# Four instead of two copies of the tiles in the third edge pass of a graph network kernel, in a new order of work

## The chip, the core and the metric

The kernel runs on one core of a Trainium2 chip. The metric is the device time of one launch in microseconds (us); lower is better. The core has five engines with an instruction queue each: TensorE (PE in the rows; PEld is its loading of weights), VectorE (DVE), ScalarE (ACT), GpSimd (POOL) and SyncE (SP). Each queue runs in order, the queues run beside each other, and they meet at semaphores. SP issues most loads, ACT issues the stores, POOL issues the gathers by index.

## What is computed

Two graph layers over 50000 nodes with 256 features and 12500 edges that are sorted by their target node. The third edge pass computes the messages of the second layer:

```python
polarity = jnp.clip(edge_attr[:, 0:1], 0.0, 1.0)
raw = edge_attr[:, 1:]
e = jax.nn.relu(raw @ W_e1.T + b_e1) @ W_e2.T + b_e2
gated = e * (polarity + 0.01)
edge_emb = gated @ W_le.T + b_le
msg = jax.nn.relu(x[src] + edge_emb)
aggr = jax.ops.segment_sum(msg, dst, num_segments=x.shape[0])
```

The rest of the second layer (`x + aggr`, two dense products with a layer norm between) is done by a later stage. The first layer has the two earlier edge passes and a dense stage.

## The kernel before

Six stages run one after the other, with a barrier between: `setup`, `edge0`, `edge1`, `dense1`, `edge2`, `dense2`. The change touches `edge2` alone. Edges are padded to 98 tiles of 128 and worked on in NB = 49 items (batches) of T = 2 tiles, that is 256 edges; KD = 2 is the number of 128-row halves of the 256 features.

What happens to one item in `edge2`, with the function, its engine and what it leaves:

- SP `load_idx` (indices of the source nodes, 4 KB), `load_raw` (two DMAs, attributes `raw` and the polarity broadcast over 65 partitions `pol`, 65 KB each), `load_line` (the target numbers of the batch, broadcast over 128 partitions, 128.5 KB).
- POOL `gather`: two indirect DMAs that fetch the rows of the source nodes into `xg`.
- DVE `scaled`: `rp = raw * pol` (L1096). ACT `rp_hi_` (L1059) and DVE `rp_lo_` (L1101) split it into a high and a low part for the products.
- PE `mlp1`: six products into `ps_r`. ACT `r_hi_` (L1064) and DVE `r_lo_` (L1105): relu and split. PE `mlp2`: four transposes of `xg` and 18 products into `ps_e`.
- ACT `message` (L1071): relu with bias into `mT`. DVE `keeps` (L1112): `keep = (line[1:] == line[:-1])`, which is 1 where the target node goes on. DVE `scan` (L1122): the running sum over equal targets, two scans that start from the end of the item before.
- PE `turn_back`: four transposes into `ps_a`; ACT `agg_` copies them out (L1077) and `store` writes them to `agg_tab` (L1082).

In the rows the prefixes of the three edge passes (`e0_`, `e1_`, `e2_`) all read `e_`, and buffer numbers are left out.

The order of the work on an engine is written by hand: `pipelined(engine, 49, [(stage, lag), ...])` goes through steps i = 0, 1, 2, ..., and in each step issues the listed stages in the order of the list, each for item i - lag. Four steps make one turn of a hardware loop. Steps before and after the loop are written out.

What may run ahead is set by the number of copies of a tile. `upto(k, u, b)` is the count that a semaphore has when item (this one - b) is done, so `wait_ge(keep_ok, upto(k, u, 2))` ahead of `load_line` waits until `keeps` of the item two before has read the same copy of `line`. `landed(...)` does the same for DMAs. All tiles of `edge2` have two copies; so `rp_hi_`, `rp_lo_` and `gather` wait for the end of `mlp2` of the item two before (`e_ps`).

Of the kernel before, what the change touches and what calls it, by code (L numbers as in the profile page):

```python
# [5 lines left out]
F32R = mybir.dt.float32r  # L6
I32 = mybir.dt.int32
# [3 lines left out]
P = 128  # L11
D = 256
HID = 512
FE = 64
KD = D // P
# [9 lines left out]
T = 2  # L25
# [8 lines left out]
class Signals:  # L34
# [10 lines left out]
    def ring(self, name, n):  # L45
        return [self.sem(f"{name}{u}") for u in range(n)] * (TURN[0] // n)
# [68 lines left out]
def landed(k, u, before=0, n=1, ring=2):  # L115


    value = TURN[0] // ring * k + u // ring - before + 1
    return 16 * n * (max(value, 0) if isinstance(k, int) else value)
# [821 lines left out]
def edge2(nc, A, W, cols, ident, idx_tab, pol_tab, x1_tab, agg_tab):  # L941
# [4 lines left out]
    with ctx:  # L946
        sb, ring, ps, S = tools(nc, ctx, "e2_")
        sem = S.sem
        idx = ring(2, "idx", [P, T, 4], I32)
        line = ring(2, "line", [P, BATCH + 1], I32)  # L950
        raw = ring(2, "raw", [FE + 1, BATCH])
        pol = ring(2, "pol", [FE + 1, BATCH])
        rp = ring(2, "rp", [FE + 1, BATCH])
        rp_r = [ring(2, "rp_hi", [FE + 1, BATCH], F32R), ring(2, "rp_lo", [FE + 1, BATCH], F32R)]
        r = [ring(2, "r_hi", [P, KD, BATCH], F32R), ring(2, "r_lo", [P, KD, BATCH], F32R)]
        xg = ring(2, "xg", [P, T, D])
        keep = ring(2, "keep", [P, BATCH])
        mT = ring(2, "mT", [P, KD, BATCH])
        sT = ring(2, "sT", [P, KD, BATCH])
        agg = ring(2, "agg", [P, T, D])  # L960
        ps_r = [ps("ps_r0"), ps("ps_r1")] * (TURN[0] // 2)
        ps_e = [ps("ps_e0"), ps("ps_e1")] * (TURN[0] // 2)
        ps_a = [ps("ps_a0"), ps("ps_a1")] * (TURN[0] // 2)

        idx_in, line_in, raw_in, xg_in, agg_out = (S.two(n) for n in (
            "idx_in", "line_in", "raw_in", "xg_in", "agg_out"))
        waited, line_ok, keep_ok, rp_ok, rp_hi, rp_lo, r_ps, r_hi, r_lo = (sem(n) for n in (
            "waited", "line_ok", "keep_ok", "rp_ok", "rp_hi", "rp_lo", "r_ps", "r_hi", "r_lo"))
        e_ps, m_ok, s_ok, a_ps, agg_ok = (sem(n) for n in ("e_ps", "m_ok", "s_ok", "a_ps", "agg_ok"))
# [3 lines left out]
        @block.sync  # L973
        def _(sp):
            def load_idx(k, u):
                sp.wait_ge(xg_in[u], landed(k, u, 1, T))
                sp.dma_start(idx[u][:], idx_tab[:, bass.ds((TURN[0] * k + u) * T * 4, T * 4)].rearrange(
                    "p (t n) -> p t n", n=4)).then_inc(idx_in[u], 16)

            def load_line(k, u):  # L980
                sp.wait_ge(keep_ok, upto(k, u, 2))
                sp.sem_inc(waited, 1)
                if item(k, u) == 0:
                    sp.wait_ge(line_ok, 1)
                    sp.dma_start(line[u][:, 1:], A["dst_line"][0:BATCH].unsqueeze(0).to_broadcast(
                        (P, BATCH))).then_inc(line_in[u], 16)
                else:
                    sp.dma_start(line[u][:], A["dst_line"][bass.ds((TURN[0] * k + u) * BATCH - 1, BATCH + 1)].unsqueeze(
                        0).to_broadcast((P, BATCH + 1))).then_inc(line_in[u], 16)

            def load_raw(k, u):
                sp.wait_ge(rp_ok, upto(k, u, 2))
                sp.dma_start(raw[u][:], A["edge_t"][:, bass.ds((TURN[0] * k + u) * BATCH, BATCH)]).then_inc(raw_in[u], 16)
                sp.dma_start(pol[u][:], pol_line[bass.ds((TURN[0] * k + u) * BATCH, BATCH)].unsqueeze(0).to_broadcast(
                    (FE + 1, BATCH))).then_inc(raw_in[u], 16)

            pipelined(sp, NB, [(load_raw, 0), (load_line, 1), (load_idx, 1)])

        @block.gpsimd
        def _(pool):  # L1000
            bound = pool.to_reg(NPAD - 1)

            def gather(k, u):
                pool.wait_ge(idx_in[u], landed(k, u))
                pool.wait_ge(e_ps, upto(k, u, 2))
                for t in range(T):
                    pool.sem_inc(waited, 1)
                    pool.indirect_dma_start(out=xg[u][:, t, :], out_offset=None, in_=x1_tab,
                                            in_offset=at(idx[u][:, t, 0:1]),
                                            bounds_check=bound, oob_is_err=False).then_inc(xg_in[u], 16)  # L1010

            pipelined(pool, NB, [(gather, 0)])

        @block.tensor
        def _(pe):
            def mlp1(k, u):
                pe.wait_ge(rp_hi, upto(k, u))
                pe.wait_ge(rp_lo, upto(k, u))
                pe.wait_ge(r_lo, upto(k, u, 2))
                for m in range(KD):  # L1020
                    final = product(pe, ps_r[u][:, m * BATCH:(m + 1) * BATCH],
                                    lambda s, _: W["we1"][s][:, 0, m * P:(m + 1) * P],
                                    lambda s, _: rp_r[s][u][:], 1)
                final.then_inc(r_ps, 1)

            def mlp2(k, u):
                pe.wait_ge(xg_in[u], landed(k, u, 0, T))
                pe.wait_ge(m_ok, upto(k, u, 2, KD))
                for m in range(KD):
                    for t in range(T):  # L1030
                        turned(pe, ps_e[u][:, m * BATCH + t * P:m * BATCH + (t + 1) * P],
                               xg[u][:, t, m * P:(m + 1) * P], ident[:], m == 0 and t == 0, False)
                pe.wait_ge(r_hi, upto(k, u))
                pe.wait_ge(r_lo, upto(k, u))
                for m in range(KD):
                    acc = ps_e[u][:, m * BATCH:(m + 1) * BATCH]
                    product(pe, acc, lambda s, _: W["bc"][s][:, 0, m * P:(m + 1) * P],
                            lambda s, _: rp_r[s][u][:], 1, fresh=False, skip=True)
                    final = product(pe, acc, lambda s, c: W["wc"][s][:, c, m * P:(m + 1) * P],
                                    lambda s, c: r[s][u][:, c, :], KD, fresh=False, skip=True)  # L1040
                final.then_inc(e_ps, 1)

            def turn_back(k, u):
                pe.wait_ge(s_ok, upto(k, u, 0, KD))
                pe.wait_ge(agg_ok, upto(k, u, 2))
                for t in range(T):
                    for c in range(KD):
                        final = turned(pe, ps_a[u][:, t * D + c * P:t * D + (c + 1) * P],
                                       sT[u][:, c, t * P:(t + 1) * P], ident[:], True, True)
                final.then_inc(a_ps, 1)  # L1050

            pipelined(pe, NB, [(mlp1, 0), (mlp2, 1), (turn_back, 2)])

        @block.scalar
        def _(act):
            def rp_hi_(k, u):
                act.wait_ge(rp_ok, upto(k, u))
                act.wait_ge(e_ps, upto(k, u, 2))
                act.activation(rp_r[0][u][:], rp[u][:], ACT.Identity).then_inc(rp_hi, 1)  # L1059

            def r_hi_(k, u):
# [4 lines left out]

            def message(k, u):
                act.wait_ge(e_ps, upto(k, u))
                act.wait_ge(s_ok, upto(k, u, 2, KD))
                for c in range(KD):  # L1070
                    act.activation(mT[u][:, c, :], ps_e[u][:, c * BATCH:(c + 1) * BATCH], ACT.Relu,  # L1071
                                   bias=cols["ble"][:, c:c + 1]).then_inc(m_ok, 1)
# [8 lines left out]
                act.wait_ge(agg_ok, upto(k, u))  # L1081
                act.dma_start(by_part(item_rows(agg_tab, k, u, BATCH)), agg[u][:]).then_inc(agg_out[u], 16)  # L1082

            pipelined(act, NB, [(message, 3), (r_hi_, 1), (rp_hi_, 0), (agg_, 4), (store, 4)])
            all_landed(act, agg_out, NB)

        @block.vector
        def _(dve):
# [1 line left out]
            dve.wait_ge(line_ok, 1)  # L1090

            def scaled(k, u):
                dve.wait_ge(raw_in[u], landed(k, u, 0, 2))
                dve.wait_ge(rp_lo, upto(k, u, 2))
                dve.wait_ge(rp_hi, upto(k, u, 2))
                dve.tensor_tensor(rp[u][:], raw[u][:], pol[u][:], ALU.mult).then_inc(rp_ok, 1)  # L1096

            def rp_lo_(k, u):
                dve.wait_ge(rp_hi, upto(k, u))
                dve.wait_ge(e_ps, upto(k, u, 2))  # L1100
                dve.tensor_tensor(rp_r[1][u][:], rp[u][:], fl(rp_r[0][u][:]), ALU.subtract).then_inc(rp_lo, 1)  # L1101

            def r_lo_(k, u):
# [3 lines left out]
                                         op1=ALU.subtract).then_inc(r_lo, 1)  # L1107

            def keeps(k, u):
                dve.wait_ge(line_in[u], landed(k, u))  # L1110
                dve.wait_ge(s_ok, upto(k, u, 2, KD))
                dve.tensor_tensor(keep[u][:], line[u][:, 1:], line[u][:, 0:BATCH],  # L1112
                                  ALU.is_equal).then_inc(keep_ok, 1)

            def scan(k, u):
                dve.wait_ge(keep_ok, upto(k, u))
                dve.wait_ge(m_ok, upto(k, u, 0, KD))
                dve.wait_ge(a_ps, upto(k, u, 2))
                dve.wait_ge(s_ok, upto(k, u, 1, KD))
                for c in range(KD):  # L1120
                    start = 0.0 if item(k, u) == 0 else sT[u - 1][:, c, BATCH - 1:BATCH]
                    dve.tensor_tensor_scan(out=sT[u][:, c, :], data0=keep[u][:], data1=mT[u][:, c, :],  # L1122
                                           initial=start, op0=ALU.mult, op1=ALU.add).then_inc(s_ok, 1)

            pipelined(dve, NB, [(scan, 4), (keeps, 2), (scaled, 0), (r_lo_, 2), (rp_lo_, 1)])


def dense2(nc, W, ones2, bias2, cols, ident, minus_half, slot_tab, x1_tab, agg_tab, out):
# [268 lines left out]
```

## Time and profile before

| | us |
|---|---|
| median of three runs | 3354.41 (3348.09 to 3359.18) |
| profiled execution, its own time | 3352.05 |
| its span, first to last instruction | 3350.3 |
| `edge2`: first load issued to last store issued | 2086.72 to 2336.82 |

The span of the profiled execution is 1.75 us shorter than its time, and its time is 2.36 us below the median. Over the whole span TensorE is busy 91%, VectorE 67%, ScalarE 50%, GpSimd 67%. In the page's 40 slices the slices of `edge2` are those in which TensorE falls to 7 or 8 tenths between two stages at 9. A matmul row gives the start and a modelled end, so consecutive matmuls overlap in the records; the distance from start to start is what one costs. The same holds for VectorE and ScalarE by some 0.08 us.

### The profile page before, as it was taken

What the parts mean: (1) busy time and instruction counts of PE and PEld (TensorE: products, weight loads), DVE (VectorE), ACT (ScalarE), POOL (GpSimd) and SP (SyncE); (2) the same over time, 40 slices, a digit from 0 to 9 for tenths busy, and PEclk for the clock granted to TensorE, in tenths of its full rate; (3) what the DMA queues carried; (4) which work ended last, traced back from release to release, by engine and by line L of the source; (5) the groups of instructions that cost most, each with busy time, mean ns of one, the idle gap of its engine ahead of it and who ended that gap; (6) DMA issues with size and microseconds to landing.
All of it is one profiled execution on the core that took longest, in us unless ns stands there. A gap on an engine that the chain in (4) does not pass through costs nothing. (4 is left out here: it accounts for less than half of the span.)

```text
span 3350.3 us, 71403 instructions
## 1 busy us (share of the span) xinstructions
PE 3049.2 (91%) x22455; PEld 2856.2 (85%) x22455; DVE 2253.5 (67%) x5385; ACT 1674.0 (50%) x2843; POOL 2234.1 (67%) x2266
## 2 busy tenths in 40 slices
PE   2777799979999999999999997887899999999997
PEld 2555799979999999999999997776799999999997
DVE  4878588846666666666666665565477777777776
ACT  0222233323333333333333333444588888888887
POOL 4776688757666666666666663443677777777774
PEclk7999899989999999999999999999899999999999
DMA  4777555557666666766666763555665556555553
GB/s 119 207 206 204 162 183 179 165 164 192 188 189 188 189 188 186 190 188 188 189 188 187 188 188 110 147 165 155 129 169 160 153 159 163 157 165 156 159 159 106
DMA packets 298987, 572.11 MB, mean 171 GB/s; under 512 B 94618, under 2 KB 172832, under 8 KB 298912
## 3 DMA queue, kind: packets, MB, share of 16 engines
q0 software_dynamic: 92512, 257.11, 33.2%
q1 hardware_dynamic: 124864, 147.06, 15.0%
q10 hardware_dynamic: 81536, 167.01, 13.5%
q8 instruction: 39, 0.64, 0.1%
q14 instruction: 36, 0.29, 0.0%
HBM read 403.50 MB, written 167.49 MB: 170 GB/s over the span
## 5 line engine op out<-in xcount | busy, mean ns | idle before, releaser
L875 ACT ACTIVATE d_hT_hi<-d_psH 128x512 fp32r<-128x512 f32 x392 | 234.4, 598 | 723.8 <-PE d_psH L153 723.8
L801 POOL DMA_INDIRECT d_pg<-p_tab,d_slot x392 | 401.1, 1023 | 204.5 <-issue 155.9
L1190 POOL DMA_INDIRECT f_ag<-agg_tab,f_slot x392 | 398.5, 1017 | 168.4 <-issue 154.2
L810 POOL DMA_INDIRECT d_qg<-q_tab,d_slot x392 | 407.9, 1040 | 119.5 <-issue 119.5
L150 PE MATMUL d_psZ<-w2r_hi,d_hT_hi 128*128 128x256 f32 x1568 | 394.0, 283 | 0.0
L151 PE MATMUL d_psZ<-w2r_lo,d_hT_hi 128*128 128x256 f32 x1568 | 393.7, 284 | 0.0
L904 DVE SCALAR_TENSOR_TENSOR d_hT_lo<-d_psH,d_hT_hi 128x512 fp32r<-128x512 f32 x392 | 270.1, 689 | 169.2 <-ACT d_hT_hi L875 169.1
L150 PE MATMUL d_psH<-d_xT_hi,w1r_hi 128*128 128x512 f32 x784 | 343.7, 438 | 0.0
L921 DVE TENSOR_TENSOR d_zs<-d_psZ,d_xb 128x512 f32<-128x512 f32 x196 | 135.6, 692 | 304.8 <-PE d_psZ L153 300.3
L151 PE MATMUL d_psH<-d_xT_lo,w1r_hi 128*128 128x512 f32 x784 | 309.8, 395 | 0.0
L151 PEld LDWEIGHTS d_psZ<-w2r_lo,d_hT_hi 128*128 128x128 f32 x1568 | 296.9, 189 | 8.1
L150 PEld LDWEIGHTS d_psZ<-w2r_hi,d_hT_hi 128*128 128x128 f32 x1568 | 295.9, 189 | 7.4
L1319 DVE TENSOR_TENSOR f_os<-f_psO,f_x 128x512 f32<-128x512 f32 x196 | 133.8, 683 | 193.8 <-PE f_psO L153 182.4
L153 PE MATMUL d_psZ<-w2r_hi,d_hT_lo 128*128 128x256 f32 x1568 | 252.4, 284 | 0.0
L1280 ACT ACTIVATE f_o<-f_os,f_o_shift,f_o_rs 128x256 f32<-128x256 f32 x392 | 203.9, 592 | 89.5 <-POOL f_o_shift L1202 89.5
L153 PE MATMUL d_psH<-d_xT_hi,w1r_lo 128*128 128x512 f32 x784 | 243.8, 392 | 0.0
L159 PE MATMUL d_psH<-ident,d_pg 128*128 128x128 f32 x1568 | 236.1, 273 | 7.0 <-DMA d_pg<-p_tab,d_slot 6.5
L1200 POOL TENSOR_TENSOR f_u_rs<-f_u_ve,minus_half 128x4 f32<-128x4 f32 x98 | 180.8, 1845 | 89.2 <-DVE f_u_ve L1343 89.2
L159 PEld LDWEIGHTS d_psH<-ident,d_pg 128*128 128x128 f32 x1568 | 190.1, 141 | 33.5 <-DMA d_pg<-p_tab,d_slot 6.9
L153 PEld LDWEIGHTS d_psZ<-w2r_hi,d_hT_lo 128*128 128x128 f32 x1568 | 214.8, 189 | 0.0
L882 ACT ACTIVATE d_x<-d_zs,d_shift,d_rs 128x256 f32<-128x256 f32 x392 | 202.8, 590 | 14.9 <-POOL d_shift L819 14.9
L817 POOL TENSOR_TENSOR d_rs<-d_ve,minus_half 128x4 f32<-128x4 f32 x98 | 102.2, 1043 | 156.0 <-DVE d_ve L935 155.9
(194 smaller groups left out, 9515.4 us busy)
## 6 DMA issues: line engine op xcount, KB each, us to landing
d_x<-in_x SPq DMA_DIRECT2D x98, 512.0 KB
x_tab<-d_x ACTq DMA_DIRECT2D x98, 512.0 KB, 4.1
f_x<-x_tab SPq DMA_DIRECT2D x98, 512.0 KB, 6.1
out_rows<-f_o ACTq DMA_DIRECT2D x98, 512.0 KB, 3.5
p_tab<-e_p ACTq DMA_DIRECT2D x49, 512.0 KB
e_line<-in_dst_line SPq DMA_DIRECT2D x144, 128.5 KB, 4.1
xT_tab<-e_xT ACTq DMA_DIRECT2D x49, 256.0 KB, 4.8
e_x<-xT_tab SPq DMA_DIRECT2D x49, 256.0 KB, 3.8
```

Source lines behind the costliest of these rows:

```text
L150: pe.matmul(ps, left(0, k), right(0, k), start=(fresh and k == 0), stop=False, skip_group_check=skip)
L151: pe.matmul(ps, left(0, k), right(1, k), start=False, stop=False, skip_group_check=skip)
L153: final = pe.matmul(ps, left(1, k), right(0, k), start=False, stop=(k == n_k - 1), skip_group_check=skip)
L159: return pe.matmul(ps, tile, ident, start=fresh, stop=closed, is_transpose=True, skip_group_check=True)
L801: pool.indirect_dma_start(out=pg[u][:, j, :], out_offset=None, in_=p1_tab, in_offset=at(slot[u][:, j:j + 1]), bounds_check=bound, oob_is_e ...
L810: pool.indirect_dma_start(out=qg[u][:, j, :], out_offset=None, in_=q2_tab, in_offset=at(slot[u][:, j:j + 1]), bounds_check=bound, oob_is_e ...
L875: act.activation(hT[0][u][:, m, :], psH[m % 2][:], ACT.Relu).then_inc(h_hi, 1)
L882: final = act.activation(x1[u][:, j, :], zs[u][:, j, :], ACT.Identity, bias=shift[u][:, j:j + 1], scale=rs[u][:, j:j + 1])
L904: dve.scalar_tensor_tensor(out=hT[1][u][:, m, :], in0=psH[m % 2][:], scalar=0.0, in1=fl(hT[0][u][:, m, :]), op0=ALU.max, op1=ALU.subtract) ...
L1190: pool.indirect_dma_start(out=ag[u][:, j, :], out_offset=None, in_=agg_tab, in_offset=at(slot[u][:, j:j + 1]), bounds_check=bound, oob_is_ ...
L1200: pool.tensor_tensor(rs[u][:], ve[u][:], minus_half[:], ALU.pow).then_inc(rooted[n], 1)
L1280: final = act.activation(result[u][:, j, :], total[u][:, j, :], ACT.Identity, bias=shift[u][:, j:j + 1], scale=rs[u][:, j:j + 1])
```

## The change

In `edge2` the tiles `idx`, `line`, `raw`, `pol`, `rp`, `rp_hi`, `rp_lo`, `xg`, `keep`, `mT` and `sT` get four copies; `r_hi`, `r_lo`, `agg` and the PSUM tiles keep two. The waits on the engines that hand these copies back go from two to four items back. And the five lists of order and lag are written anew:

```diff
-            pipelined(sp, NB, [(load_raw, 0), (load_line, 1), (load_idx, 1)])
+            pipelined(sp, NB, [(load_idx, 0), (load_raw, 0), (load_line, 2)])
...
-            pipelined(pe, NB, [(mlp1, 0), (mlp2, 1), (turn_back, 2)])
+            pipelined(pe, NB, [(turn_back, 7), (mlp1, 0), (mlp2, 1)])
...
-            pipelined(act, NB, [(message, 3), (r_hi_, 1), (rp_hi_, 0), (agg_, 4), (store, 4)])
+            pipelined(act, NB, [(message, 4), (rp_hi_, 0), (store, 9), (r_hi_, 2), (agg_, 8)])
...
-            pipelined(dve, NB, [(scan, 4), (keeps, 2), (scaled, 0), (r_lo_, 2), (rp_lo_, 1)])
+            pipelined(dve, NB, [(rp_lo_, 4), (scaled, 0), (r_lo_, 5), (keeps, 6), (scan, 8)])
```

The waits that change, by their kind:

```diff
             def load_line(k, u):
-                sp.wait_ge(keep_ok, upto(k, u, 2))
+                sp.wait_ge(keep_ok, upto(k, u, 4))
...
             def load_raw(k, u):
-                sp.wait_ge(rp_ok, upto(k, u, 2))
+                sp.wait_ge(rp_ok, upto(k, u, 4))
...
             def gather(k, u):
-                pool.wait_ge(idx_in[u], landed(k, u))
-                pool.wait_ge(e_ps, upto(k, u, 2))
+                pool.wait_ge(idx_in[u], landed(k, u, ring=4))
+                pool.wait_ge(e_ps, upto(k, u, 4))
...
             def rp_hi_(k, u):
                 act.wait_ge(rp_ok, upto(k, u))
-                act.wait_ge(e_ps, upto(k, u, 2))
+                act.wait_ge(e_ps, upto(k, u, 4))
...
             def scaled(k, u):
-                dve.wait_ge(raw_in[u], landed(k, u, 0, 2))
-                dve.wait_ge(rp_lo, upto(k, u, 2))
-                dve.wait_ge(rp_hi, upto(k, u, 2))
+                dve.wait_ge(raw_in[u], landed(k, u, 0, 2, ring=4))
+                dve.wait_ge(rp_lo, upto(k, u, 4))
+                dve.wait_ge(rp_hi, upto(k, u, 4))
...
             def keeps(k, u):
-                dve.wait_ge(line_in[u], landed(k, u))
-                dve.wait_ge(s_ok, upto(k, u, 2, KD))
+                dve.wait_ge(line_in[u], landed(k, u, ring=4))
+                dve.wait_ge(s_ok, upto(k, u, 4, KD))
```

SyncE, in the loop of `edge2`, as it stood before. The first rows end a turn's last step; the number at a tile's name is its copy. `line` goes out between the `pol` of one step and the `idx` of the same step.

```order
L993 DMA e2_raw0<-in_edge_t 65x256
L994 DMA e2_pol0<-pol_tab 65x256
L981 ISA
L988 ISA
L988 DMA e2_line1<-in_dst_line 128x257
L976 ISA
L977 ISA
L977 DMA e2_idx1<-idx_tab 128x8
L993 ISA
L993 DMA e2_raw1<-in_edge_t 65x256
L994 DMA e2_pol1<-pol_tab 65x256
```

The same place now:

```order
L993 DMA e2_raw0<-in_edge_t 65x256
L994 DMA e2_pol0<-pol_tab 65x256
L981 ISA
L988 ISA
L988 DMA e2_line2<-in_dst_line 128x257
L977 ISA
L977 DMA e2_idx1<-idx_tab 128x8
L992 REGISTER_ALU
L993 ISA
L993 DMA e2_raw1<-in_edge_t 65x256
L994 DMA e2_pol1<-pol_tab 65x256
```

What moved: the `line` that is loaded ahead of `raw1` and `pol1` is that of the item two before instead of one before, so it fills copy 2; `idx1` is that of the coming item.

VectorE, in the steps just ahead of its loop, before: `keeps` and `scaled` of a step stand side by side behind the scan.

```order
L1122 SCALAR_TENSOR_TENSOR e2_sT0<-e2_keep0,e2_sT1,e2_mT0 128x256 x2
L1112 TENSOR_TENSOR e2_keep0<-e2_line0 128x256
L1096 TENSOR_TENSOR e2_rp0<-e2_raw0,e2_pol0 65x256
L1105 SCALAR_TENSOR_TENSOR e2_r_lo0<-e2_ps_r0,e2_r_hi0 128x512
L1101 TENSOR_TENSOR e2_rp_lo1<-e2_rp1,e2_rp_hi1 65x256
L1122 SCALAR_TENSOR_TENSOR e2_sT1<-e2_keep1,e2_sT0,e2_mT1 128x256 x2
```

VectorE at the same place now:

```order
L1101 TENSOR_TENSOR e2_rp_lo2<-e2_rp2,e2_rp_hi2 65x256
L1096 TENSOR_TENSOR e2_rp2<-e2_raw2,e2_pol2 65x256
L1105 SCALAR_TENSOR_TENSOR e2_r_lo1<-e2_ps_r1,e2_r_hi1 128x512
L1112 TENSOR_TENSOR e2_keep0<-e2_line0 128x256
L1122 SCALAR_TENSOR_TENSOR e2_sT2<-e2_keep2,e2_sT1,e2_mT2 128x256 x2
L1101 TENSOR_TENSOR e2_rp_lo3<-e2_rp3,e2_rp_hi3 65x256
L1096 TENSOR_TENSOR e2_rp3<-e2_raw3,e2_pol3 65x256
```

What moved: `keeps` (L1112) stood ahead of `scaled` (L1096) in a step and two items behind it; now it stands behind `scaled` and `r_lo_`, six items behind.

## Rows read from the trace of the kernel before

**Rows 1.** Timeline of SP's queue, first load of `edge2`: start us, duration, operation

```profile
2086.72 0.35 SPq L993 DMA_DIRECT2D e_raw<-in_edge_t  x1
```

**Rows 2.** Timeline of ACT's queue, last store of `edge2`

```profile
2336.82 0.38 ACTq L1082 DMA_DIRECT2D agg_tab<-e_agg  x1
```

**Rows 3.** Windows: the loop of `edge2`: busy per engine, granted clock, DMA share, GB/s

```profile
2110.00:2330.00 220.00, 183.03 (x1453) 172.48 (x1451) 139.85 (x269) 101.69 (x228) 95.78 (x90) 0.99 0.59 162
```

**Rows 4.** Waits, 2100 to 2330 us: total us, times, longest

```profile
ACT e_rp_hi L1059 <- PE e_ps_e L153: 87.4, 45, 5.2
...
PEld e_ps_r L150 <- ACT e_rp_hi L1059: 34.7, 37, 1.3
```

**Rows 5.** Timeline of PE, one step: start, duration, operation, idle before

```profile
2191.76 0.38 PE L150 MATMUL e_ps_r<-e_rp_hi,we_hi 65*128 65x256 f32 x1 [1.05 <-DVE e_rp_lo L1101]
...
2192.56 0.60 PE L159 MATMUL e_ps_e<-ident,e_xg 128*128 128x128 f32 x4
...
2195.17 0.60 PE L159 MATMUL e_ps_a<-ident,e_sT 128*128 128x128 f32 x4
2196.40 0.36 PE L150 MATMUL e_ps_r<-e_rp_hi,we_hi 65*128 65x256 f32 x1 [0.63 <-ACT e_rp_hi L1059]
```

**Rows 6.** Timeline of ACT, the same step

```profile
2195.43 0.42 ACT L1059 ACTIVATE e_rp_hi<-e_rp 65x256 fp32r<-65x256 f32 x1 [2.06 <-PE e_ps_e L153]
```

**Rows 7.** Timeline of DVE, the same stretch

```profile
2190.17 0.41 DVE L1096 TENSOR_TENSOR e_rp<-e_raw,e_pol 65x256 f32<-65x256 f32 x1
2190.50 0.68 DVE L1105 SCALAR_TENSOR_TENSOR e_r_lo<-e_ps_r,e_r_hi 128x512 fp32r<-128x512 f32 x1
2191.10 0.41 DVE L1101 TENSOR_TENSOR e_rp_lo<-e_rp,e_rp_hi 65x256 fp32r<-65x256 f32 x1
2192.82 1.39 DVE L1122 TENSOR_TENSOR_SCAN e_sT<-e_keep,e_sT,e_mT 128x256 f32<-128x256 f32 x2 [1.31 <-ACT e_mT L1071]
2194.25 0.42 DVE L1112 TENSOR_TENSOR e_keep<-e_line 128x256 f32<-128x256 int32 x1
...
2195.88 0.42 DVE L1101 TENSOR_TENSOR e_rp_lo<-e_rp,e_rp_hi 65x256 fp32r<-65x256 f32 x1 [0.27 <-ACT e_rp_hi L1059]
```

**Rows 8.** SP's own waits, 2080 to 2345 us: total us, times, longest

```profile
SPq L982 <- DVE e_keep L1112: 83.7, 44, 4.5
```

**Rows 9.** Timeline of SP's queue, the same stretch

```profile
2194.91 0.36 SPq L988 DMA_DIRECT2D e_line<-in_dst_line  x1
2197.22 0.36 SPq L977 DMA_DIRECT2D e_idx<-idx_tab  x1
2198.12 0.34 SPq L993 DMA_DIRECT2D e_raw<-in_edge_t  x1
2198.56 0.33 SPq L994 DMA_DIRECT2D e_pol<-pol_tab  x1
```

**Rows 10.** Timeline of SP's queue in the loop of `edge1`

```profile
502.10 0.33 SPq L599 DMA_DIRECT2D e_line<-in_dst_line  x1
502.64 0.33 SPq L588 DMA_DIRECT2D e_idx<-idx_tab  x1
```

**Rows 11.** Timeline of SP's queue, loads in the head of `edge2`

```profile
2090.31 0.37 SPq L994 DMA_DIRECT2D e_pol<-pol_tab  x1
2090.80 0.35 SPq L988 DMA_DIRECT2D e_line<-in_dst_line  x1
...
2092.11 0.37 SPq L994 DMA_DIRECT2D e_pol<-pol_tab  x1
```

**Rows 12.** Timeline of DVE, third and fourth `scaled` of `edge2`

```profile
2092.65 0.42 DVE L1096 TENSOR_TENSOR e_rp<-e_raw,e_pol 65x256 f32<-65x256 f32 x1 [0.88 <-DMA e_pol<-pol_tab]
...
2094.60 0.42 DVE L1096 TENSOR_TENSOR e_rp<-e_raw,e_pol 65x256 f32<-65x256 f32 x1
```

**Rows 13.** DMA issues, `edge2` (2080 to 2345 us): KB each, median us to landing

```profile
f_slot<-slot_tab SPq DMA_DIRECT2D x4, 2.0 KB, 3.0
```

**Rows 14.** DMA issues, `edge1` (400 to 660 us)

```profile
e_line<-in_dst_line SPq DMA_DIRECT2D x38, 128.5 KB, 4.0
```

More of the change, by code:

```diff
@@ L948, in edge2 @@
         sem = S.sem
[L949 to L954, printed above, removed]
+        idx = ring(4, "idx", [P, T, 4], I32)
+        line = ring(4, "line", [P, BATCH + 1], I32)
+        raw = ring(4, "raw", [FE + 1, BATCH])
+        pol = ring(4, "pol", [FE + 1, BATCH])
+        rp = ring(4, "rp", [FE + 1, BATCH])
+        rp_r = [ring(4, "rp_hi", [FE + 1, BATCH], F32R), ring(4, "rp_lo", [FE + 1, BATCH], F32R)]
         r = [ring(2, "r_hi", [P, KD, BATCH], F32R), ring(2, "r_lo", [P, KD, BATCH], F32R)]
[L956 to L959, printed above, removed]
+        xg = ring(4, "xg", [P, T, D])
+        keep = ring(4, "keep", [P, BATCH])
+        mT = ring(4, "mT", [P, KD, BATCH])
+        sT = ring(4, "sT", [P, KD, BATCH])
         agg = ring(2, "agg", [P, T, D])
@@ L963, in edge2 @@
         ps_a = [ps("ps_a0"), ps("ps_a1")] * (TURN[0] // 2)
-        idx_in, line_in, raw_in, xg_in, agg_out = (S.two(n) for n in (
-            "idx_in", "line_in", "raw_in", "xg_in", "agg_out"))
+        idx_in, line_in, raw_in, xg_in = (S.ring(n, 4) for n in ("idx_in", "line_in", "raw_in", "xg_in"))
+        agg_out = S.two("agg_out")
         waited, line_ok, keep_ok, rp_ok, rp_hi, rp_lo, r_ps, r_hi, r_lo = (sem(n) for n in (
@@ L975, in load_idx @@
             def load_idx(k, u):
-                sp.wait_ge(xg_in[u], landed(k, u, 1, T))
+                sp.wait_ge(xg_in[u], landed(k, u, 1, T, ring=4))
                 sp.dma_start(idx[u][:], idx_tab[:, bass.ds((TURN[0] * k + u) * T * 4, T * 4)].rearrange(
@@ L1026, in mlp2 @@
             def mlp2(k, u):
-                pe.wait_ge(xg_in[u], landed(k, u, 0, T))
+                pe.wait_ge(xg_in[u], landed(k, u, 0, T, ring=4))
                 pe.wait_ge(m_ok, upto(k, u, 2, KD))
@@ L1068, in message @@
                 act.wait_ge(e_ps, upto(k, u))
-                act.wait_ge(s_ok, upto(k, u, 2, KD))
+                act.wait_ge(s_ok, upto(k, u, 4, KD))
                 for c in range(KD):
@@ L1099, in rp_lo_ @@
                 dve.wait_ge(rp_hi, upto(k, u))
-                dve.wait_ge(e_ps, upto(k, u, 2))
+                dve.wait_ge(e_ps, upto(k, u, 4))
                 dve.tensor_tensor(rp_r[1][u][:], rp[u][:], fl(rp_r[0][u][:]), ALU.subtract).then_inc(rp_lo, 1)
@@ L1117, in scan @@
                 dve.wait_ge(m_ok, upto(k, u, 0, KD))
-                dve.wait_ge(a_ps, upto(k, u, 2))
+                dve.wait_ge(a_ps, upto(k, u, 4))
                 dve.wait_ge(s_ok, upto(k, u, 1, KD))
```

## Prediction

> **What bounds the kernel now.** The change touches one stage, so I first found its stretch and then read the views of that stretch alone: windows, waits, one step of the timeline, and SyncE's queue.
>
> The stage lasts 2336.82 - 2086.72 = 250.1 us from first load to last store [rows 1, 2]. No engine is full: TensorE is busy 183 of 220 us, VectorE 140, ScalarE 102, GpSimd 96, the DMA engines 59% [rows 3]. So a circle of waits sets the pace, and the longest waits name it [rows 4]: ScalarE's `rp_hi_` waits 87.4 us for the end of `mlp2`, and TensorE's `mlp1` in turn for `rp_hi_`. In one step [rows 5 to 7]: `mlp1` starts at 2191.76, `mlp2` at 2192.56, `turn_back` at 2195.17; the end of `mlp2` releases `rp_hi_` at 2195.43, `rp_lo_` runs at 2195.88, and the next `mlp1` starts at 2196.40. That is 4.64 us from start to start, of which TensorE stands idle 0.63 (1.05 in the step before). The cause is that `rp_hi` and `rp_lo` have two copies: they can't be written before `mlp2` of the item two before has read them. The mean step is somewhat longer, about 4.8 us (the 250 us less a head of some 15, over 49 items), since one step in four carries the turn of the loops.
>
> **What the change takes away.** With four copies `rp_hi_`, `rp_lo_` and `gather` wait for `mlp2` of the item four before, which is over by a full step or more. The circle of 4.64 us is gone. TensorE's own work per step is 3.41 us (2191.76 to 2195.17) and `turn_back`, at most its 0.60: 4.0 us at most [rows 5]. VectorE's is 0.33 for `scaled`, 0.60 for `r_lo_`, 0.41 each for `rp_lo_` and `keeps` and 1.4 for the two scans: 3.2 us [rows 7]. `turn_back` seven behind, scans eight behind and stores nine behind only lengthen the run-out, priced below. Matmuls, vector instructions and bytes stay as many as they were; the longer written-out heads are executed once and I price them at nothing, with 1 us either way.
>
> **What the change adds: a circle through SyncE's queue.** This is the step on which the forecast rests. In step i SyncE now issues `idx`(i), `raw`(i), `pol`(i) and then `line`(i-2), and `load_line`(i-2) waits until `keeps` has read the copy of four items before, so for `keeps`(i-6). VectorE runs `keeps` six behind: `keeps`(i-6) stands in VectorE's own step i, behind `scaled`(i). Queued behind the waiting `load_line` on SyncE are `idx`(i+1), `raw`(i+1) and `pol`(i+1), and VectorE's `scaled`(i+1) waits for these two. So `raw` is never further ahead than one item, though it has four copies, and each step holds one whole DMA round trip: `keeps`(i-6), four DMAs issued, the landing of `pol`(i+1), `scaled`(i+1), `r_lo_`, `keeps`(i-5). Before, SyncE waited for `keeps` too, 83.7 us in all [rows 8], but that `keeps` (two behind, for the line one behind) stood in the step before, ahead of `scaled`, and `scaled` had its data a step earlier; it never waited in the loop.
>
> The sum of the circle:
> - `keeps` itself 0.42, from 2194.25 [rows 7];
> - from its end (2194.67) to the issue of `line` at 2194.91: 0.24 [rows 7, 9];
> - `line` to `idx`: 0.54, from the loop of the second pass [rows 10];
> - `idx` to `raw`: the one row here is a loop turn with 0.90 [rows 9]; an ordinary one I take at the same 0.54 [rows 10], and the turn's extra 0.36 once in four steps, 0.09;
> - `raw` to `pol`: 0.44 [rows 9];
> - issue of `pol` to the start of `scaled`: this is the unknown, 2.5, see below;
> - `scaled` to the start of `r_lo_` 0.33, `r_lo_` to the next instruction 0.60 [rows 7].
>
> Together 0.42 + 0.24 + 0.54 + 0.54 + 0.09 + 0.44 + 2.5 + 0.33 + 0.60 = 5.7 us per step. The scans (1.4) and `rp_lo_` (0.4) of VectorE lie inside the round trip (0.24 + 0.54 + 0.54 + 0.44 + 2.5 = 4.3 us) and cost nothing; so does TensorE's 4.0, and would still at a clock some tenths lower.
>
> The landing of `pol`: in the head of the stage `pol` issued at 2090.31 is used at 2092.65, and VectorE was waiting for it: 2.34 us. The next one, issued at 2092.11 behind a line, an index and a raw load as in the new circle, is used at 2094.60 without a wait, so 2.49 is its upper bound [rows 11, 12]. Those are in a stretch in which hardly any gathers ran. In or near the loaded stage a 2 KB load of slots lands after 3.0 us [rows 13], and a 128.5 KB line in the second pass after 4.0 [rows 14]. The bounds are therefore 2.34 and 4.0; I take 2.5, since the nearest row by size, queue and company is the 2.49 one, and the longer step leaves the DMA engines less loaded than now. The Trainium skill ("DMA: Bandwidth & Descriptors", section on the anatomy of one DMA) gives about 2.0 us fixed plus the bytes at 436 GB/s, for another issue path; by that estimate 65 KB take 2.15 us and the step would be 5.35. The same page's section on latency lets the memory's part grow from 0.2 to 2 us at high load, which speaks for the upper bound.
>
> **Head and end of the stage.** The circle holds from the step of `keeps`(0), step 6, on: 48 - 6 = 42 rounds lie between `scaled`(6) and `scaled`(48). Ahead of them: the fourth `scaled` came 7.9 us after the first load (2086.72 to 2094.60), and three more steps at about 3 us, paced by the gathers and their indices, make 17. Behind: TensorE still has 5.5 steps of 4.0 for the items that have passed `scaled`, 22 us, then message, scan, transposes, copy and issue of the last item, 4 us, and some of the ten late stores, whose two copies wait for landings, may come later still: 30, between 26 and 36. Sum: 17 + 42 x 5.7 + 30 = 286 us against 250.1. The stage gets 36 us longer, and nothing after the barrier can take it back. 3352.05 + 36 = 3388 in the profiled execution's terms, which is 2.4 below the median; I forecast **3390**.
>
> **Rivals.**
> 1. The change does what its copies allow: the loads run ahead and TensorE sets the pace. This needs `load_line`(i-2) to wait for something older than I read. For it: the 87.4 us of wait go, and four copies of all that is loaded are there. Against it: the two order listings show `line2` right ahead of `raw1`, and `keep0` behind `rp2`. Price: 17 + 42 x 4.1 + 30 = 219, 31 less: 3323. Here the Trainium skill's first page ("Trainium Kernel Development and Optimization", best practices) stands too, with its advice to buffer so that DMA overlaps with compute.
> 2. The circle is there, but the landing under the load of gathers and stores is like the line's 4.0 us: the step is 7.2, the stage 17 + 302 + 32 = 351, the time 3455. With the 3.0 of [rows 13] it is 6.2, 307 and 3411. It decides against me from a landing of about 3.3 us on.
> 3. The circle is shorter: issues as close as in the written-out head (`line` to `pol` 1.31 instead of 1.61, [rows 11]) and a landing of 2.34: 0.42 + 0.24 + 1.31 + 2.34 + 0.33 + 0.60 = 5.24, the stage 16 + 220 + 27 = 263, the time 3367. To come out at no change the step would have to be 4.82, that is a landing of 1.6 us, under every row.
>
> **How the numbers follow.** The circle at a step of 5.2 to 6.4 us (3365 to 3418): 0.73, my forecast among it. Slower than that by load: 0.12. The time within 0.3% (10 us; about what a measurement of this kernel can tell from no change): 0.04. Faster, rival 1: 0.11. The range 3365 to 3430 takes in the circle's own bounds and the 3.0 us landing with some room; it leaves out rival 1 and the 4.0 us landing. Faster 0.11, same 0.04, slower 0.85.
>
> **What would show it.** In the profile after, VectorE's longest wait in the stage should be `scaled` for the DMA of `pol`, about 2 us a step, some 40 times, where there was none in the loop; the waits of `rp_hi_` on `mlp2` should be gone; SyncE should wait for `keeps` and then issue four DMAs in a row, 1.6 us from `line` to `pol`; `scaled` should start every 5.7 us. TensorE should be busy near 70% in the stage. If `scaled` has no DMA wait and steps are near 4 us, my reading of the queue is wrong; if steps are 6 us or more with the right waits, only the landing was mis-sized.

## The result, and the profile after

The changed kernel takes 3413.28 us (median of 6 runs, 3412.10 to 3417.52), the kernel before 3355.86 us beside it (6 runs). The ratio is 1.0177, with a 95% interval of 1.0164 to 1.0189: slower by 57 us, where 36 us were forecast and the range ended at 3430. The profiled execution after has a span of 3410.3 us against 3350.3.

The stage carries the loss. Its first load is issued at 2090.24 us and its last store, the row below, at 2397.44: 307.2 us against 250.1 [rows 1, 2]. Its start at 2090.24 instead of 2086.72 is a difference of the unchanged stages ahead of it: over all kernels below this start lies between 2085.35 and 2093.20, save for the two that store more in the first stage.

Timeline of ScalarE's queue after, the last store:

```profile
2397.44 0.38 ACTq L1082 DMA_DIRECT2D agg_tab<-e_agg  x1
```

Windows after, the same 220 us stretch as in [rows 3] (busy us of TensorE, its weight loads, VectorE, ScalarE, GpSimd; granted clock; DMA share; GB/s):

```profile
2110.00:2330.00 220.00, 167.44 (x1152) 161.85 (x1152) 104.90 (x213) 75.73 (x180) 86.67 (x74) 0.86 0.46 127
```

Every engine does less in the same time, and the DMA engines are busy 46% instead of 59%: the stage waits for latencies. TensorE issues 1152 instructions (products and transposes) instead of 1453, and its granted clock, a mean of the two levels 1.2 and 2.4 GHz, fell from 0.99 to 0.86.

Waits after, 2110 to 2370 us (total us, times, longest):

```profile
ACT e_agg L1077 <- PE e_ps_a L159: 153.8, 38, 7.6
DVE e_rp L1096 <- DMA e_pol<-pol_tab: 123.3, 38, 5.3
POOL e_xg L1008 <- PE e_ps_e L153: 91.7, 32, 7.7
...
PE e_ps_e L150 <- DVE e_r_lo L1105: 60.4, 27, 3.5
```

The waits of [rows 4] (`rp_hi_` for the end of `mlp2`, `mlp1` for `rp_hi_`) are gone. In their place VectorE's `scaled` waits for the landing of `pol`, 123.3 us in 38 steps, where in the old loop it waited not once. TensorE now waits for `r_lo_`, which stands right behind `scaled` on VectorE, so that wait is handed on. The largest row, ScalarE for `turn_back`, is idle time of an engine with much room; it follows from the step and doesn't set it.

SyncE's own waits after, 2100 to 2370 us; [rows 8] is the first of these rows before:

```profile
SPq L982 <- DVE e_keep L1112: 165.7, 44, 5.1
SPq L977 <- DMA e_xg<-x_tab,e_idx: 3.9, 2, 2.2
```

One round of the circle, SyncE's queue:

```profile
2198.60 0.36 SPq L988 DMA_DIRECT2D e_line<-in_dst_line  x1
2199.16 0.36 SPq L977 DMA_DIRECT2D e_idx<-idx_tab  x1
2199.77 0.33 SPq L993 DMA_DIRECT2D e_raw<-in_edge_t  x1
2200.20 0.35 SPq L994 DMA_DIRECT2D e_pol<-pol_tab  x1
```

and VectorE in the step before and in the part that releases this `line`:

```profile
2191.48 0.42 DVE L1096 TENSOR_TENSOR e_rp<-e_raw,e_pol 65x256 f32<-65x256 f32 x1 [4.51 <-DMA e_pol<-pol_tab]
...
2194.06 0.40 DVE L1101 TENSOR_TENSOR e_rp_lo<-e_rp,e_rp_hi 65x256 fp32r<-65x256 f32 x1
2197.00 0.42 DVE L1096 TENSOR_TENSOR e_rp<-e_raw,e_pol 65x256 f32<-65x256 f32 x1 [2.55 <-DMA e_pol<-pol_tab]
2197.35 0.68 DVE L1105 SCALAR_TENSOR_TENSOR e_r_lo<-e_ps_r,e_r_hi 128x512 fp32r<-128x512 f32 x1
2197.95 0.41 DVE L1112 TENSOR_TENSOR e_keep<-e_line 128x256 f32<-128x256 int32 x1
```

`keeps` ends at 2198.36, `line` goes out 0.24 us later, and idx, raw and pol follow by 0.56, 0.61 and 0.43. VectorE has long done its scan and `rp_lo_` and stands idle until `pol` lands. It is so in every round: in all 42 the issue of `line` follows the end of `keeps` by 0.09 to 0.25 us, and `r_lo_` starts 0.34 to 0.49 us after `scaled`, so VectorE never waits for TensorE within the circle.

The mean step, from the seventh `scaled` to the last:

```profile
2107.29 0.42 DVE L1096 TENSOR_TENSOR e_rp<-e_raw,e_pol 65x256 f32<-65x256 f32 x1 [0.86 <-DMA e_pol<-pol_tab]
...
2365.23 0.42 DVE L1096 TENSOR_TENSOR e_rp<-e_raw,e_pol 65x256 f32<-65x256 f32 x1 [3.68 <-DMA e_pol<-pol_tab]
```

(2365.23 - 2107.29) / 42 = 6.14 us. From the issue of `pol` to the start of `scaled`, over the last 42 items, the mean is 2.84 us, but it is not one value: 2.1 to 2.4 in about half of the steps, up to 4.1 in others, so that steps of 5.5 us and of 6.5 to 7.5 us mostly alternate. "Landing" below means this mean. Most of the long ones fall where gathers stand around `pol`. For the `pol` of 2200.20 above, used 4.12 us later, GpSimd's queue has these:

```profile
2198.94 1.53 POOL L1008 DMA_INDIRECT e_xg<-x_tab,e_idx  x1 [0.31 <-issue]
2202.28 1.00 POOL L1008 DMA_INDIRECT e_xg<-x_tab,e_idx  x1 [1.81 <-PE e_ps_e L153]
```

The `pol` of the round before, issued at 2194.68 with no gather within 2.9 us of it, is used after 2.32.

### The profile page after: what moved, and what is told of

Read it like the earlier page. It is cut to its first block and busy times, and to the rows that moved or that the text cites. A ratio compares the mean times of both kernels' runs of the same rounds, so it can differ in the third digit from the quotient of the medians.

```text
span 3410.3 us, 71403 instructions
## 1 busy us (share of the span) xinstructions
PE 3078.8 (90%) x22455; PEld 2889.8 (85%) x22455; DVE 2246.5 (66%) x5385; ACT 1669.8 (49%) x2843; POOL 2247.6 (66%) x2266
## 5 line engine op out<-in xcount | busy, mean ns | idle before, releaser
L1008 POOL DMA_INDIRECT e_xg<-x_tab,e_idx x98 | 114.7, 1170 | 181.1 <-PE e_ps_e L153 91.7
## 6 DMA issues: line engine op xcount, KB each, us to landing
e_line<-in_dst_line SPq DMA_DIRECT2D x144, 128.5 KB
```

## The experiments

All kernels are the changed one with the edit shown; four of them leave out loads, gathers or parts of stores, and compute something else than the layer, to measure what these cost. "Step" is the mean from the seventh to the last `scaled` unless something else is said, "stage" the time from first load to last store, both from the profiled execution.

| kernel | median us | ratio to before (95%) | stage | step | landing |
|---|---|---|---|---|---|
| before | 3355.86 | | 250.1 | 4.87 | - |
| changed | 3413.28 | 1.0177 (1.0164 to 1.0189) | 307.2 | 6.14 | 2.84 |
| line four behind | 3358.69 | 1.0016 (1.0003 to 1.0030) | 251.5 | 4.89 | 2.89 |
| keeps ahead of scaled | 3373.17 | 1.0054 (1.0036 to 1.0072) | 264.1 | 5.13 | 2.93 |
| line four, idx three behind | 3307.86 | 0.9854 (0.9834 to 0.9873) | 201.2 | 3.73 | - |
| copies, old order | 3310.29 | 0.9868 (0.9847 to 0.9889) | 204.3 | 3.88 | - |
| copies, old order, new SyncE list | 3302.14 | 0.9849 (0.9825 to 0.9873) | 202.5 | 3.87 | - |
| raw ahead of idx | 3398.69 | 1.0135 (1.0114 to 1.0157) | 298.5 | 5.92 | 3.24 |
| four gathers | 3395.00 | 1.0121 (1.0094 to 1.0148) | 288.5 | 5.77 | 2.51 |
| small stores | not comparable | | 293.5 | 5.88 | 2.57 |
| four gathers, small stores | not comparable | | 288.0 | 5.74 | 2.45 |
| four lines | 3368.44 | 1.0057 (1.0038 to 1.0076) | 266.1 | 5.23 | 2.44 |

A dash stands where `scaled` doesn't wait for the load in the loop. For "line four behind" and "keeps ahead of scaled" it waits for `pol` in 32 and 38 of 43 steps, so their landings are in part upper bounds. The two kernels that are not comparable ran once each, with extra stores in the first stage; only their third edge pass is read. The ratios are of each kernel's own comparison; the kernel before had 3353.5 to 3356.2 us in these.

**Is it the circle? The line four behind.**

```diff
-            pipelined(sp, NB, [(load_idx, 0), (load_raw, 0), (load_line, 2)])
+            pipelined(sp, NB, [(load_idx, 0), (load_raw, 0), (load_line, 4)])
```

> The changed kernel with one number altered: SyncE issues the line of the item four before instead of two before, so that load_line waits for a keeps that VectorE ran two steps earlier. Circle theory (each step holds one round trip keeps, line, idx, raw, pol, scaled): the circle opens, scaled no longer waits for pol in the loop, the step falls from 6.14 us to 3.9 to 4.4 us, TensorE's pace, and the third edge pass shrinks from 307 us to 225 to 245 us: 3330 to 3350 us in all, faster than the kernel before. Rival: TensorE's low clock in the pass (0.86) and its two short bursts per twelve us come from the deep lags (scans eight behind, transposes seven behind), and they set the pace: then lags of the line do nothing and the time stays at 3400 to 3415 us.

55 us came back by one number, which the rival (deep lags and clock) had excluded. But 3358.7 is above the 3330 to 3350 that was expected, and the step is 4.89. SyncE's own waits in this kernel, 2100 to 2330 us, show what is left:

```profile
SPq L977 <- DMA e_xg<-x_tab,e_idx: 109.9, 38, 7.9
SPq L982 <- DVE e_keep L1112: 8.7, 4, 3.2
```

The wait for `keeps` is nearly gone, and `load_idx` has become what raw is queued behind: it waits until the gather of the item four before has landed. One round, GpSimd, SyncE and VectorE of this kernel:

```profile
2212.33 1.08 POOL L1008 DMA_INDIRECT e_xg<-x_tab,e_idx  x1 [1.99 <-PE e_ps_e L153]
2213.72 1.00 POOL L1008 DMA_INDIRECT e_xg<-x_tab,e_idx  x1 [0.30 <-issue]
```

```profile
2217.95 0.36 SPq L977 DMA_DIRECT2D e_idx<-idx_tab  x1
2218.55 0.33 SPq L993 DMA_DIRECT2D e_raw<-in_edge_t  x1
2218.98 0.33 SPq L994 DMA_DIRECT2D e_pol<-pol_tab  x1
```

```profile
2221.50 0.42 DVE L1096 TENSOR_TENSOR e_rp<-e_raw,e_pol 65x256 f32<-65x256 f32 x1 [0.68 <-DMA e_pol<-pol_tab]
2221.84 0.68 DVE L1105 SCALAR_TENSOR_TENSOR e_r_lo<-e_ps_r,e_r_hi 128x512 fp32r<-128x512 f32 x1
```

and then TensorE (the start of `mlp2`, and the `turn_back` behind it) and GpSimd:

```profile
2223.89 0.60 PE L159 MATMUL e_ps_e<-ident,e_xg 128*128 128x128 f32 x4
...
2226.47 0.60 PE L159 MATMUL e_ps_a<-ident,e_sT 128*128 128x128 f32 x4
```

```profile
2227.45 1.29 POOL L1008 DMA_INDIRECT e_xg<-x_tab,e_idx  x1 [1.19 <-PE e_ps_e L153]
```

The end of `mlp2`(i-7) releases the gather of item i-3; 5.62 us after its start `idx`(i+1) goes out, 3.55 us after that `scaled`(i+1) runs; `r_lo_`(i-4), 0.94 us with `scaled`, stands behind it and is needed by `mlp2`(i-4). That starts 1.45 us later, since `turn_back` and `mlp1` stand ahead of it on TensorE, takes 2.58, and 0.98 us after it the gather of item i starts. That is three items on in 15.12 us, 5.04 each. In the mean over 32 such rounds the stretches from gather to idx, to `scaled`, to the end of `r_lo_` and to the gather are 5.46, 4.02, 0.98 and 3.99 us, 14.45 or 4.82 an item. A second circle lay behind the first. How much of the last stretch is TensorE's other work, in part at the lower clock (0.96 in the mean of 2130 to 2330 us), was not tested.

**The place of `keeps`.**

```diff
-            pipelined(dve, NB, [(rp_lo_, 4), (scaled, 0), (r_lo_, 5), (keeps, 6), (scan, 8)])
+            pipelined(dve, NB, [(rp_lo_, 4), (keeps, 6), (scaled, 0), (r_lo_, 5), (scan, 8)])
```

> The changed kernel with VectorE's keeps, still six items behind, moved ahead of scaled in its list (rp_lo, keeps, scaled, r_lo, scan); SyncE's list is the changed one. Circle theory: the round trip keeps, line, idx, raw, pol, scaled no longer closes within one step, since keeps doesn't stand behind scaled; it needs two steps, 3.7 us each. What is left is the second circle over gather and idx, 4.9 us a step: 3350 to 3365 us, as with the line four behind. Rival (the six items of lag of keeps or the company of the loads cost the time, not the place): 3400 us or more.

3373 us and a step of 5.13: 40 of the 57 us go by moving one instruction past two others at the same lag. The time is 8 us above what was expected; both waits of SyncE are there now (2120 to 2270 us, SyncE's own waits):

```profile
SPq L977 <- DMA e_xg<-x_tab,e_idx: 52.0, 20, 4.3
SPq L982 <- DVE e_keep L1112: 29.5, 17, 3.0
```

**Both circles open.** The line goes four items behind and the index three, and raw and pol are issued first in the step:

```diff
-            pipelined(sp, NB, [(load_idx, 0), (load_raw, 0), (load_line, 2)])
+            pipelined(sp, NB, [(load_raw, 0), (load_line, 4), (load_idx, 3)])
```

> The changed kernel with SyncE's list as raw and pol of this item, the line of the item four before, the index of the item three before. With the line alone four behind, 4.89 us a step were left and SyncE waited 109.9 us for landed gathers ahead of idx: a second circle over three steps, mlp2 of an item, gather, its landing, idx, raw, pol, scaled, r_lo, mlp2. Two-circle theory: with idx three behind, the gather that it waits for is seven items old, both circles are open, TensorE sets the pace at 3.8 to 4.1 us a step as with the copies in the old order (3.88), and the deep lags only add some 10 us of run-out: 3315 to 3330 us. Rival: the two copies of agg, whose stores ScalarE waits for with the messages queued behind, are a third circle over two steps: 4.3 us or more a step, 3335 us or more.

The time is below the expected stretch: 3307.9 us, 1.5% faster than the kernel before. Windows, 2130 to 2250 us, first of the changed kernel, then of this one:

```profile
2130.00:2250.00 120.00, 90.62 (x610) 87.52 (x608) 58.67 (x119) 39.94 (x96) 45.41 (x40) 0.84 0.46 125
```

```profile
2130.00:2250.00 120.00, 120.00 (x1033) 120.00 (x1033) 98.78 (x195) 67.58 (x160) 67.80 (x65) 1.00 0.73 214
```

TensorE is busy throughout, at a granted clock of 1.00. The step is (2262.75 - 2132.35) / 35 = 3.73 us, from the starts of `scaled`. A third circle through the stores did not show. All the deep lags of the change and its lists on TensorE, ScalarE and VectorE are still in this kernel, so these as such cost nothing beyond head and run-out; the step is even 0.14 us shorter than in the old order below.

**The copies without the new order.** All lists as before, the copies and waits as changed. The change had rewritten these four; GpSimd's list, `[(gather, 0)]`, is the same in every kernel:

```diff
-            pipelined(sp, NB, [(load_idx, 0), (load_raw, 0), (load_line, 2)])
+            pipelined(sp, NB, [(load_raw, 0), (load_line, 1), (load_idx, 1)])
...
-            pipelined(pe, NB, [(turn_back, 7), (mlp1, 0), (mlp2, 1)])
+            pipelined(pe, NB, [(mlp1, 0), (mlp2, 1), (turn_back, 2)])
...
-            pipelined(act, NB, [(message, 4), (rp_hi_, 0), (store, 9), (r_hi_, 2), (agg_, 8)])
+            pipelined(act, NB, [(message, 3), (r_hi_, 1), (rp_hi_, 0), (agg_, 4), (store, 4)])
...
-            pipelined(dve, NB, [(rp_lo_, 4), (scaled, 0), (r_lo_, 5), (keeps, 6), (scan, 8)])
+            pipelined(dve, NB, [(scan, 4), (keeps, 2), (scaled, 0), (r_lo_, 2), (rp_lo_, 1)])
```

> The four copies and the waits four items back, but all five orders and lags as in the kernel before. It separates the copies from the new order. Circle theory: in the old order keeps runs two behind and the line one behind, so with four copies load_line waits for a keeps three steps old, no round trip is left in a step, and the old circle of mlp2 and rp_hi is gone too: a step of 3.8 to 4.2 us, the pass at 205 to 220 us, 3310 to 3325 us in all. Rival: the copies themselves cost (more loads in flight make landings longer, which is why pol takes up to 4.1 us after the change): then it is no faster than the kernel before, 3355 us or more.

3310.3 us, inside the expected stretch. Windows of this kernel:

```profile
2130.00:2250.00 120.00, 119.55 (x994) 116.20 (x993) 91.91 (x186) 68.76 (x156) 66.46 (x63) 1.00 0.77 205
```

So the change is a gain of some 45 us (copies) and then a loss of 103 us (order at four copies) in one. More loads in flight did no harm that shows in the time, at a DMA share of 77%. The new order with two copies was not run.

**SyncE's new list alone, beside the copies.** As the last kernel, but with `[(load_idx, 0), (load_raw, 0), (load_line, 2)]` on SyncE.

> Four copies, SyncE's new list (idx, raw and pol, line two behind), and the old lists on TensorE, ScalarE and VectorE. SyncE's list is the one in which a waiting line holds back raw and pol. Circle theory: the list does harm only together with keeps six behind; with keeps two behind in the old VectorE list the line's wait is for a keeps of four steps ago, so the step is TensorE's 3.9 us and the time 3305 to 3320 us. Rival: SyncE's list alone is the cause: a step of 5 us or more and 3360 us or more.

3302.1 us, 3 us below the expected stretch. SyncE's own waits in this kernel, 2120 to 2270 us:

```profile
SPq L977 <- DMA e_xg<-x_tab,e_idx: 60.7, 22, 3.7
SPq L982 <- DVE e_keep L1112: 0.6, 1, 0.6
```

The same list that holds raw back in the changed kernel is harmless here, where `keeps` runs two behind. SyncE even waits 60.7 us for gathers, with raw queued behind, and it costs nothing: `scaled` finds its data in every step of the loop. This kernel has three old lists at once; that VectorE's is the partner rests on the kernel with `keeps` moved, which touches nothing else. The harm is in the pair of SyncE's list and the place of `keeps`. The three kernels at 3302 to 3310 us have intervals that overlap; which is the best of them is not settled.

**What the landing is made of.** Four kernels for the term that the forecast had sized too small. First, raw and pol ahead of idx:

```diff
-            pipelined(sp, NB, [(load_idx, 0), (load_raw, 0), (load_line, 2)])
+            pipelined(sp, NB, [(load_raw, 0), (load_idx, 0), (load_line, 2)])
```

> The changed kernel with raw and pol issued ahead of idx in each of SyncE's steps. Circle theory: idx (0.55 to 0.6 us of issue) leaves the round trip and the step gets shorter by just that, 6.14 to about 5.55 us, the time by 42 x 0.58 = 24 us to about 3389 us; keeps, its position and the scans are untouched. Rival (TensorE or the load on the DMA engines sets the pace): an order among loads that are all issued within two us changes nothing, 3410 to 3415 us.

The time fell by 15 us, not 24, and the step by 0.22, not 0.58. The issue time did leave the circle, but the landing rose to 3.24 us: issued closer behind the line, `pol` lands later after its own issue. Then the gathers, of which only the first four items' are left (SyncE's and TensorE's waits for the others are left out too):

```diff
             def gather(k, u):
+                if item(k, u) is None or item(k, u) >= 4:
+                    return
```

> The changed kernel, but GpSimd gathers only the first four items; later items use these rows again, so that part of the messages is left out of the computation. It measures what lengthens the landing of pol, which was 2.1 to 2.4 us in half of the steps and 3.0 to 4.1 us in the others. Load theory: the gathers that TensorE releases in pairs stand in pol's way; without them pol lands in about 2.3 us in every step, the step falls from 6.14 to about 5.55 us and the time by 42 x 0.6 = 25 us to about 3387 us. Rival (the landing is lengthened by the stores or by SyncE's own four loads): step and time stay within 5 us of the changed kernel.

The time fell by 18 us where 25 were expected, the step to 5.77, the landing to 2.51 instead of 2.3. Some long landings stay (3.1, 3.7 us). The stores, of which an eighth of the columns is left:

```diff
             def store(k, u):
                 act.wait_ge(agg_ok, upto(k, u))
-                act.dma_start(by_part(item_rows(agg_tab, k, u, BATCH)), agg[u][:]).then_inc(agg_out[u], 16)
+                act.dma_start(by_part(item_rows(agg_tab, k, u, BATCH))[:, :, 0:32], agg[u][:, :, 0:32]).then_inc(agg_out[u], 16)
```

> The changed kernel, but each store of sums writes only 32 of its 256 columns; the table is filled with zeros in the first stage instead (49 us or so of extra stores there, so only the step within the third edge pass is to be read), and most of the sums are left out of the result. Leaving out the gathers took pol's landing from 2.84 us in the mean to 2.51. Load theory: the stores hold the rest of the difference to the 2.2 us of an unloaded landing; with small stores the mean landing falls by 0.2 to 0.3 us and the step from 6.14 to 5.8 or 5.9 us. Rival: the rest comes from SyncE's own four loads: landing and step stay within 0.1 us.

Landing 2.57, step 5.88, both as expected. Then both at once:

> The changed kernel with both edits that were tried singly: only the first four items are gathered, and stores write 32 of 256 columns (the table is zeroed in the first stage; parts of messages and sums are left out, and only the step within the third edge pass is to be read). Singly they took the landing of pol from 2.84 to 2.51 and to 2.57 us. Load theory: together they leave SyncE's own loads alone, the landing is 2.2 to 2.35 us in the mean with no alternation between steps, and the step 5.5 to 5.6 us. Rival (something besides load lengthens it, such as TensorE's clock): 2.5 us or more and the alternation stays.

The landing is 2.45 and the step 5.74, above the expected 2.2 to 2.35 and 5.5 to 5.6: the two effects don't add up, and some 0.2 us over a quiet landing are of something else. Last, the lines, with SyncE's wait for `keeps` left in place (the wait of `keeps` for the lines that are not loaded is left out):

```diff
             def load_line(k, u):
                 sp.wait_ge(keep_ok, upto(k, u, 4))
                 sp.sem_inc(waited, 1)
+                if item(k, u) is None or item(k, u) >= 4:
+                    return
```

> The changed kernel, but only the first four lines are loaded; later items use these again, so that the sums run over wrong groups, while SyncE still waits for keeps of the item six before in each step. Putting raw ahead of idx had taken 0.58 us of issue out of the circle and the step fell by 0.22 only, as pol's landing rose from 2.84 to 3.24 us in the mean. Theory: pol stands in the queue behind the line's 128.5 KB and lands by the line's pace when issued closer to it. Then without the line both its issue (0.56) and 0.3 to 0.5 us of landing go: pol lands in 2.3 to 2.5 us, the step is 5.1 to 5.3 us, the time 3413 - 42 x 0.95 = 3373 us. Rival: the landing is set by gathers and stores alone: it stays at 2.8 us or rises, the step is 5.6 us or more, the time 3390 us or more.

3368.4 us, step 5.23, landing 2.44. `pol` now follows the wait by one DMA less and lands 0.4 us sooner, with all gathers and stores running. So the 128.5 KB line ahead of it lengthens the landing as much as the gathers do (0.40 us and 0.33); whether by standing in the same queue or by its bytes on the shared DMA engines is not shown. The circle is still closed in this kernel (waits, 2110 to 2330 us):

```profile
DVE e_rp L1098 <- DMA e_pol<-pol_tab: 94.3, 41, 6.4
```

In these six kernels (the changed one and the five of this part) the step is landing plus issue and vector work. For the changed kernel the terms are, from the rows above, 0.41 for `keeps`, 0.24, 0.56, 0.61, 0.43, and 0.35 and 0.60 on VectorE, with 0.09 for the turn of the loop as in the prediction: 3.29. The means over all 42 rounds come to 3.30. With the landing: 3.29 + 2.84 = 6.13 against 6.14; 3.29 + 2.51 = 5.80 against 5.77; 3.29 + 2.57 = 5.86 against 5.88; 3.29 + 2.45 = 5.74 against 5.74; less the 0.61 of idx, 2.68 + 3.24 = 5.92 against 5.92. With the lines left out and 0.56 less, 2.73 + 2.44 = 5.17 against 5.23. Nothing is left over in the loop in which TensorE's lower clock could have cost something.

## Why the prediction was right, and where it was not

- **The old circle goes: right.** The wait of `rp_hi_` on `mlp2` is gone, and the copies in the old order take 45 us off, with a step of 3.88 us instead of 4.87. TensorE's own work, put at 4.0 us at most, fits.
- **A circle through SyncE's queue: right, and shown from both sides.** Moving `keeps` in VectorE's list, lagging the line in SyncE's, or restoring the lists of TensorE, ScalarE and VectorE together each opens it.
- **The sum of the circle: one term too small.** `pol` to `scaled` was taken as 2.5 us and measured 2.84; the forecast had leant on the 2.49 of the stage's head [rows 11, 12], and the 3.0 of [rows 13] was the nearer one. Its sum, 307 us and 3411, is almost the measured one, but that row is a 2 KB load of another stage, so the closeness is partly luck. The reason given for it, that the longer step unloads the DMA engines, is true of the share (46% instead of 59%), but the gathers, the stores and the line still fall into the same few microseconds as `pol`: leaving them out one at a time took 0.33, 0.27 and 0.40 us off the landing. The other terms came to 3.29 instead of 3.20, mostly `idx` to `raw`, 0.61 instead of 0.54. In the prediction's sum, 2.5 for the landing is thus the term that was mis-sized. Together 0.44 us a step, 18.5 us over 42 rounds.
- **Head and run-out.** 17.05 us (17 forecast) from 2090.24 to 2107.29, though by two misses that cancel: the fourth `scaled` came after 8.7 us and not 7.9, the next three steps took 8.35 and not 9. And 32.2 us (30 forecast) from 2365.23 to 2397.44. In sum 17.05 + 42 x 6.14 + 32.2 = 307.2, where 286 was forecast; the missing 21 us are 18.5 and 2.2.
- **Rival 1's price was wrong.** It put the kernel at 3323 us if the line didn't hold raw back. That case was made: it is 3358.7 us, since the second circle, gather to idx, was behind the first. The prediction named `idx` as queued behind the waiting line but never followed what `load_idx` itself waits for. 3308 us, below that price, takes both edits.
- **Rival 2 and 3** are the two ends of the landing. It was 2.1 to 2.4 us in 19 of 42 steps and near 4.0 in four, and the mean lies between. Rival 3's shorter issues (1.31 us from `line` to `pol`) did not come: 1.60 in the rows above.
- **Signs in the profile.** `line` to `pol` is 1.60 us in the rows and 1.7 in the mean, as said. `scaled` waits about 3 us a step, not 2. TensorE's busy share is 76%, not 70, as it ran partly at the lower clock: 167.44 us for 1152 instructions, where at the 183.03 us for 1453 of before they would have taken 145 us, 66%.

The Trainium skill's estimate ("DMA: Bandwidth & Descriptors", section on the anatomy of one DMA), fitted for GpSimd's issue path, of about 2.15 us for `pol` is close to the shortest landing seen, 2.10 us. The same page's section "Latency and other measured facts" lets the fixed part grow with the load of the memory; the direction agrees with the 2.84 mean and the 4.1 us maximum here.

## What to carry to other kernels

When an issuing queue takes several loads in order, a wait in front of one is a wait in front of all that follow, so the number of copies of a tile alone doesn't say how far ahead it is loaded: here `raw` had four and was one item ahead. For each wait in that queue, write down in which step of the consumer the awaited instruction runs, and whether it stands behind the consumer of the next load: if so, a whole DMA round trip is in every step. After one such circle is opened, look for the next before pricing the gain, and test copies and order apart, since one can hide the other's gain.

## What the runs showed that had not been expected

- The mean DMA share doesn't order the landings; what stands close to the load does. `pol` (65 KB) landed after 2.84 us in the mean at a DMA share of 0.47 (2130 to 2330 us, as all shares here). Without the line ahead of it the landing was 2.44 at nearly the same share, 0.45; without gathers and with small stores it was 2.45 at half of that, 0.23; and when `pol` was issued 0.6 us closer behind the line it was 3.24 at 0.48.
- TensorE's granted clock fell to 0.86 in the stage although its work per step stayed the same. It had stood idle 2.6 and 3.3 us ahead of its bursts:

```profile
2231.72 0.36 PE L150 MATMUL e_ps_e<-e_rp_hi,bc_hi 65*128 65x256 f32 x1 [3.27 <-DVE e_r_lo L1105]
...
2243.61 0.55 PE L150 MATMUL e_ps_e<-e_rp_hi,bc_hi 65*128 65x256 f32 x1 [2.63 <-DVE e_r_lo L1105]
```

  The first burst starts at the upper level and then falls to the lower one, the second starts at the lower level (0.55 us for a product that takes 0.36 otherwise). Windows of 2 us around the first show the granted clock (the number behind GpSimd's) at 0.69, 0.50 and 0.95:

```profile
2232.00:2234.00 2.00, 2.00 (x14) 2.00 (x13) 1.53 (x3) 0.00 (x0) 0.00 (x0) 0.69 0.14 40
2234.00:2236.00 2.00, 2.00 (x12) 2.00 (x11) 0.23 (x1) 0.00 (x0) 0.11 (x1) 0.50 0.32 95
2236.00:2238.00 2.00, 2.00 (x18) 2.00 (x18) 2.00 (x5) 1.95 (x5) 1.70 (x2) 0.95 0.21 25
```

  Before the change no idle time of TensorE in the same stretch (2110 to 2330 us) was longer than 1.53 us, and the clock stood at 0.99. By the sums above the lower level cost nothing in the loop, as VectorE, SyncE and the landing set the step. In the run-out, where TensorE works off what is left, the clock was 0.88 (2365 to 2398 us), and part of its 2.2 us over the forecast may be that; it was not tested.
